# Moving wide normalization steps of layer 0's last two row pairs from VectorE to ScalarE

**Trace summary.** The page is one execution under the profiler, slowest core; times in us unless marked ns, Lnnn a source line. Parts: engine busy times, 40 slices in busy tenths (PEclk is TensorE's granted clock), DMA queues, the critical chain, the costliest instruction groups (busy, mean ns, idle before and its releaser), DMA issues.

```text
span 609.8 us, 11631 instructions; the slowest of 8 cores (607.0 to 609.8 us)
## 1 busy us (share of the span) xinstructions
PE 578.2 (95%) x4557; PEld 198.3 (33%) x4557; DVE 568.9 (93%) x883; ACT 430.0 (71%) x944; POOL 3.7 (1%) x8
## 2 busy tenths in 40 slices
PE   2599999999999998989999799999999999999997
PEld 2424423223323222223332233333332333333235
DVE  5799787999998899999999999999899999999966
ACT  3879969978876659653769854974967769596612
POOL 0000000000000000000000000000000000000001
PEclk9789999999999999989999999999999999999999
DMA  8999999999999954000003000000000000000000
GB/s 232 277 335 340 332 328 341 339 335 343 335 339 334 323 156 139 2 1 2 1 2 123 18 1 2 1 1 2 3 1 1 2 1 1 2 1 2 3 1 11
DMA packets 11292, 76.37 MB, mean 125 GB/s; under 512 B 2073, under 2 KB 2073, under 8 KB 2658
## 3 DMA queue, kind: packets, MB, share of 16 engines
q1 hardware_dynamic: 11234, 75.59, 37.9%
HBM read 75.31 MB, written 0.28 MB: 124 GB/s over the span
## 4 chain that ended last, share of the span: by engine, by line
PE 70%; DVE 19%; DMA 4%; issue 4%; ACT 2%; POOL 0%; DVEq 0%; POOLq 0%; ACTq 0%
PE ps L1546 27%; PE ps L1345 15%; PE ps L1554 13%; DVE T L1010 8%; PE ps L1354 8%; DVE T0s L1010 3%; DMA raw<-in_adj 3%; DVE T L877 3%; DVE x_h L1010 2%; PE ps L1601 1%; DMA x_h<-in_x 1%; PE ps L1375 1%; PE ps L1215 1%; PE ps L1265 1%; ACT pos L382 1%
## 5 line engine op out<-in xcount | busy, mean ns | idle before, releaser
L1010 DVE SCALAR_TENSOR_TENSOR T<-R,th,M 128x512 f32<-128x512 f32 x272 | 183.3, 741 | 0.0
L877 DVE SCALAR_TENSOR_TENSOR T<-r,th,pos 128x1024 f32<-128x1024 f32 x128 | 158.1, 1276 | 13.1 <-PE ps L1354 6.8
L382 ACT ACTIVATE pos<-raw 128x2048 bf16<-128x2048 int32 x64 | 120.8, 1906 | 25.5 <-DMA raw<-in_adj 25.2
L632 ACT ACTIVATE Ws<-h,bt 128x64 f32<-128x64 f32 x512 | 128.9, 337 | 5.6 <-PE ps L1554 4.7
L1345 PE MATMUL ps<-T,wh 128*64 128x512 f32 x512 | 121.0, 608 | 5.7 <-DVE T L877 5.7
L1546 PE MATMUL ps<-T,Ws 128*32 128x512 f32 x1088 | 124.6, 598 | 0.7 <-DVE T L1010 0.7
L1010 DVE SCALAR_TENSOR_TENSOR T0s<-R,th,M 128x512 f32<-128x512 f32 x136 | 93.7, 742 | 0.1
L622 ACT ACTIVATE M<-Mt,onesF 128x512 bf16<-128x512 bf16 x64 | 46.2, 722 | 56.4 <-DVE T L1010 27.8
L1010 DVE SCALAR_TENSOR_TENSOR x_h<-R,th,M 128x512 f32<-128x512 f32 x104 | 70.1, 743 | 2.4 <-ACT M L622 2.4
L1554 PE MATMUL ps<-T,bt 128*32 128x512 f32 x544 | 65.2, 600 | 2.9 <-DVE T L1010 2.9
L1354 PE MATMUL ps<-T,d0e 128*32 128x512 f32 x512 | 64.3, 605 | 1.0 <-DVE T L877 1.0
(11 more groups left out here) (221 smaller groups left out, 338.7 us busy)
## 6 DMA issues: line engine op xcount, KB each, us to landing
raw<-in_adj SPq DMA_DIRECT2D x64, 1024.0 KB, 18.8
R<-row_scores SPq DMA_DIRECT2D x3, 2048.0 KB, 10.0
x_h<-in_x SPq DMA_DIRECT2D x2, 512.0 KB, 6.6
A0s<-in_qkv SPq DMA_DIRECT2D x1, 390.0 KB
bt<-in_a SPq DMA_DIRECT2D x1, 256.0 KB
row_scores<-sT SPq DMA_DIRECT2D x1, 144.0 KB
bt<-in_Pw SPq DMA_DIRECT2D x1, 128.0 KB
out<-res SPq DMA_DIRECT2D x1, 128.0 KB, 2.1
```

The costliest lines, as they stand in the source:

```text
L382: nc.scalar.activation(pos[:, u // 2 % PN, :, u % 2 * CH:(u % 2 + 1) * CH], raw[:, u % RS, :, :], ACT.Relu)\
L632: w = nc.scalar.activation(Ws[:, u, h, :], h0[:, jt, :], ACT.Copy, scale=dd[:, jt, S * H + h:S * H + h + 1])
L877: nc.vector.scalar_tensor_tensor(out=T0[:, num % TS, :], in0=r0[:, p % 2, :], scalar=th0[:, jt:jt + 1], in1=pos[:, (p * NG1 + jt // UJ) % ...
L1010: p = nc.vector.scalar_tensor_tensor(out=T[u][:, h, :], in0=R[g % 2][:, h, :], scalar=th[:, jt, S * H + h:S * H + h + 1], in1=M[:, num % U ...
```

**Starting point.**

- median time: 608.19 us (3 runs; lowest 608.18)
- the profiled execution: 611.6 us; span of its slowest core 609.8 us
- spans of the 8 cores: 607.0 to 609.8 us
- granted TensorE clock, by core: 0.986 to 0.992
- busy PE / DVE / ACT: 578.2 (95%) / 568.9 (93%) / 430.0 us (71%)
- chain that ended last: PE 70%, DVE 19%, DMA 4%, issue 4%, ACT 2%
- adjacency load (64 x 1 MB): DMA share 0.99 up to 200 us, 0.03 from 240 us

**Task.**

```python
def layernorm(x):                       # no affine part, eps 1e-5
    return (x - mean(x)) / sqrt(var(x) + eps)

h = maximum(layernorm(x), 0)
# layer 0: one head
Wh = h @ W
e = leaky_relu((Wh @ a_src)[:, None] + (Wh @ a_dst)[None, :], 0.2)
x = x + elu(softmax(where(adj > 0, e, -9e15), axis=1) @ Wh)
h = maximum(layernorm(x), 0)
# layer 1: 8 heads, edge classes clip(adj, 0, 7), valid where adj >= 0
e = S1[rows, class] + S2[cols, class]
e = where(valid, leaky_relu(e, 0.2), 0)
x = x + (softmax(e, axis=1) @ V).reshape(n, 512) @ Pw + Pb
```

**Patch.** For the last two pairs of layer 0 alone:

- the product of the sums with the reciprocal and the product of the mean with the absent flags go from VectorE (`finish_step` 3 and 4, one operation of 128x512 each) to ScalarE (`pair_finish`, eight operations of 128x64 each);
- the squares are made by ScalarE with accumulation (`pair_square`, eight operations), so that VectorE's sum over them falls away; for pair 3 VectorE made the squares itself before;
- the last step of the normalization (max with 0, times the inverse root) goes from VectorE to ScalarE (`pair_scaled`, eight operations);
- pair 2's inverse root steps (12 operations of 128x8) go from layer 0's tiles 29 and 30 to between the T operations 6 to 17 of layer 1; pair 3's finish, ELU and normalization steps, the score maxima and the transposes go a few places later.

```diff
+            def pair_finish(q):
+                hc = h0[:, q * IB2:(q + 1) * IB2, :]
+                sums = ps[:, 6, :].rearrange("p (b m f) -> p m b f", m=2, f=F)
+                act.wait_ge(rec_ready, q + 1)
+                act.wait_ge(mean_sb, 1)
+                act.wait_ge(h_ready, q)
+                for t in range(IB2):
+                    w = nc.scalar.activation(fin0[:, t, :], whmean[:, :], ACT.Copy, scale=den0[:, 0, t:t + 1])
+                w.then_inc(fin_made, 1)
+                for t in range(IB2):
+                    w = nc.scalar.activation(hc[:, t, :], sums[:, t // IB, t % IB, :], ACT.Copy, scale=den0[:, 2, t:t + 1])
+                w.then_inc(h_mul, 1)
+
+            def pair_scaled(q):
+                t0 = q * IB2
+                act.wait_ge(rr_made, 2 + q - NP + 2)
+                for t in range(t0, t0 + IB2):
+                    w = nc.scalar.activation(h0[:, t, :], h0[:, t, :], ACT.Relu, scale=stat[:, 2, t:t + 1])
+                w.then_inc(ln_done, 1)
+
             def pair_square(q):
+                if q >= NP - 2:
+                    act.wait_ge(ln_cen, q + 3)
+                    for t in range(IB2):
+                        w = nc.scalar.activation(sq1[:, t, :], h0[:, q * IB2 + t, :], ACT.Square,
+                                                 accum_out=stat[:, 0, q * IB2 + t:q * IB2 + t + 1])
+                    w.then_inc(ln_sq, 1)
+                    return
...
                     if p > 0 and g == 4:
+                        if p == NP - 1:
+                            pair_finish(NP - 2)
                         pair_elu(p - 1)
...
                 def wrap_up(jt):                     # ScalarE
+                    if jt == 1:
+                        pair_scaled(NP - 2)
+                    if jt == 3:
+                        pair_finish(NP - 1)
                     if jt == 4:
                         pair_elu(NP - 1)
-                    if jt in (5, 6, 10, 11):
-                        t_out({5: 4, 6: 5, 10: 6, 11: 7}[jt])
+                    if jt == 5:
+                        pair_hT(NP - 2)
+                        pair_square(NP - 1)
+                    if jt in (6, 7, 11, 12):
+                        t_out({6: 4, 7: 5, 11: 6, 12: 7}[jt])
                     if jt == 8:
+                        pair_scaled(NP - 1)
+                    if jt == 9:
                         pair_hT(NP - 1)
...
                 mask(0, 2)
-                pair_hT(NP - 2)
...
             # VectorE, ln_step: for run >= NP the sum (n == 2) and the last step (n == LN_LAST) return at once
             # VectorE, finish_step: for q >= NP - 2 steps 3 and 4 return at once
                 elif n == 5:
+                    if q >= NP - 2:
+                        dve.wait_ge(fin_made, q - NP + 3)
+                        dve.wait_ge(h_mul, q - NP + 3)
...
+            FINISH_AT_LAST, ELU_AT_LAST = {16: (0, 1), 17: (2,), 21: (5,)}, {21: 0, 26: 1}
+            LN_AT_LAST = {26: (0,), 27: (1,)}
...
-                FINISH_AT, LN_AT = {24: 0, 25: 1, 26: 2, 27: 3, 28: 4, 30: 5}, 41
+                FINISH_AT, LN_BEFORE, LN_AT = {24: 0, 25: 1, 26: 2, 34: 5}, 3, 44
                 def wrap_up(p):                      # VectorE
                     if p in FINISH_AT:
                         finish_step(NP - 1, FINISH_AT[p])
-                    if p in (32, 40):
-                        elu_step(NP - 1, 0 if p == 32 else 1)
-                    if LN_AT <= p <= LN_AT + LN_LAST:
-                        pair_ln(NP - 1, p - LN_AT, square=True)
+                    if p in (35, 43):
+                        elu_step(NP - 1, 0 if p == 35 else 1)
+                    if LN_BEFORE + 3 <= p < LN_BEFORE + LN_LAST:
+                        pair_ln(NP - 2, p - LN_BEFORE)
+                    if LN_AT <= p < LN_AT + 2:
+                        pair_ln(NP - 1, p - LN_AT)
+                    if LN_AT + 8 <= p < LN_AT + 5 + LN_LAST:
+                        pair_ln(NP - 1, p - LN_AT - 5)
...
             # the steps of the score maxima at p = 66 go to 70, at 92 to 112 to 100 to 120
             # TensorE: pair_hT(NP - 2) from the end of pass 3 to after tile 4 of layer 1; pair_hT(NP - 1) after tile 8, was 7
```

More of the change, by code:

```diff
@@ L214, in graph_attention_share @@
         rr_made, wh_ps, wh_sb, wh_sa = sem("rr_made"), sem("wh_ps"), sem("wh_sb"), sem("wh_sa")
+        h_mul, fin_made = sem("h_mul"), sem("fin_made")
         h_relu, hsum_ps, hm_sb, mean_ps, mean_half, mean_sb = (sem("h_relu"), sem("hsum_ps"), sem("hm_sb"), sem("mean_ps"),
@@ L767, in _, with ln_step @@
             link = Chain(dve, vstep)
-            def ln_step(n, t0, t1, run, square=False):
+            def ln_step(n, t0, t1, run):
                 s, v, rr, t = (stat[:, m, t0:t1] for m in range(4))
@@ L785, in ln_step @@
                         .then_inc(ln_cen, 1)
+                elif n == 2 and run >= NP:
+                    return
                 elif n == 2:
[L787 to L791, removed]
+                    dve.wait_ge(ln_sq, run + 1)
                     link.mark(nc.vector.tensor_reduce(s, D, AX.X, ALU.add))
                 elif n == 3:
+                    if run >= NP:
+                        dve.wait_ge(ln_sq, run + 1)
                     link.mark(nc.vector.tensor_scalar(v, s, 1.0 / F, EPS, ALU.mult, ALU.add))
@@ L807, in ln_step @@
                     step = nc.vector.scalar_tensor_tensor(out=rr, in0=t, scalar=1.5, in1=rr, op0=ALU.add, op1=ALU.mult)
-                    if n == LN_LAST - 1 and run < 2:
+                    if n == LN_LAST - 1 and (run < 2 or run >= NP):
                         step.then_inc(rr_made, 1)
@@ L811, in ln_step @@
                         link.mark(step)
+                elif n == LN_LAST and run >= NP:
+                    return
                 elif n == LN_LAST:
@@ L891, in finish_step @@
                         dve.wait_ge(h_ready, q)
+                    if q == NP - 1:
+                        dve.wait_ge(fin_made, 1)
                     link.mark(nc.vector.tensor_scalar(absent, dens, 0.0, None, ALU.is_le))
@@ L896, in finish_step @@
                     nc.vector.reciprocal(rec, dn).then_inc(rec_ready, 1)
+                elif n == 3 and q >= NP - 2:
+                    return
+                elif n == 4 and q >= NP - 2:
+                    return
                 elif n == 3:
@@ L921, in elu_step, with pair_ln @@
                                                    op1=ALU.add).then_inc(x_made, 1)
-            def pair_ln(q, n, square=False):
-                ln_step(n, q * IB2, (q + 1) * IB2, q + 2, square)
+            def pair_ln(q, n):
+                ln_step(n, q * IB2, (q + 1) * IB2, q + 2)
             VALUES0_AT = {0: (0, TG), 1: (TG, G8), 4: (G8, 2 * G8)}
@@ L952, in _ @@
                     if p > 0:
-                        for n in FINISH_AT.get(jt, ()):
+                        for n in (FINISH_AT_LAST if p == NP - 1 else FINISH_AT).get(jt, ()):
                             finish_step(p - 1, n)
-                        if jt in ELU_AT:
-                            elu_step(p - 1, ELU_AT[jt])
-                        for n in LN_AT.get(jt, ()):
+                        elu_at = ELU_AT_LAST if p == NP - 1 else ELU_AT
+                        if jt in elu_at:
+                            elu_step(p - 1, elu_at[jt])
+                        for n in (LN_AT_LAST if p == NP - 1 else LN_AT).get(jt, ()):
                             pair_ln(p - 1, n)
@@ L1100, in wrap_up @@
                                                           pb[:, :].unsqueeze(1).to_broadcast([P, IB, F]), ALU.add))
-                    if p == 66:
+                    if p == 70:
                         link.mark(nc.vector.tensor_reduce(bmp[:, 0, H:n * H],
                                                           bt[:, 0:JE, H:n * H].rearrange("p t c -> p c t"), AX.X, ALU.max))
-                    if p == 92:
+                    if p == 100:
                         dve.wait_ge(t_sb, NI)
@@ L1108, in wrap_up @@
                                                           bt[:, JE:NT, cols].rearrange("p t c -> p c t"), AX.X, ALU.max))
-                    if p == 94:
+                    if p == 102:
                         link.after_all()
                         nc.vector.tensor_tensor(bmx[:, cols], bmp[:, 0, cols], bmp[:, 1, cols], ALU.max).then_inc(bm_in, 1)
-                    if p == 97:
+                    if p == 105:
                         dve.wait_ge(bm_tr, 1)
                         link.mark(nc.vector.tensor_reduce(bm8[cols, :], ps[cols, 6, 0:P], AX.X, ALU.max))
-                    if p == 98:
+                    if p == 106:
                         link.after_all()
                         nc.vector.tensor_copy(bmrep[cols, :], bm8[cols, :].to_broadcast([n * H, P])).then_inc(bm_rep, 1)
-                    if p == 108:
+                    if p == 116:
                         dve.wait_ge(bm_ps, 1)
```

(26 more changed lines are left out.)

**After the run.** New time over old: 1.0235, so slower.

The kernel with the change takes 623.13 us, before 608.87 us (the median now of four executions, where the table above had three): a ratio of 1.0235, interval 1.0219 to 1.025. Each median includes one execution in a slower state of the chip; the ratio and its interval leave these out. The kernel is 14 us slower, and the time lies far above the range that was given. The profiled execution took 623.35 us; the spans of its cores go from 612.8 to 621.5 us, before from 607.0 to 609.8 us. The profiled execution before took 611.6 us, 2.7 us more than its median, so the two profiles show 11.75 of the 14 us.

The account below looks back on a forecast made before the run. VectorE was taken to bound the seam between the layers and layer 1's first 16 tiles, TensorE later. Gross 4.8 us less 3.0 gives 1.8, with perhaps 0.7 more 2.5 us: 605.7 us, between 601.5 and 609.5.

Parts of the forecast that it names:

- time won at the seam is passed on to the end: Between the layers and in layer 1's first 16 tiles VectorE bounds; time won there lets TensorE start its full stretch sooner.
- the sum: Whole kernel: 4.8 us gross less 3.0 us of VectorE standing, plus perhaps 0.7 us from earlier products, 2.5 us won.
- each wide operation taken away: VectorE loses operations of about 0.68 us: 3.4 us for pair 3 in layer 1, 1.4 us for pair 2 at layer 0's end.
- the bursts of ScalarE: ScalarE has room in total, but its added work comes at set times, so VectorE stands twice, 3.0 us together.
- The strongest way to the other side: ScalarE so far behind that staged values reach TensorE late at several tiles, each wait kept: 612 us; no separate chance given.
- ScalarE's prices: ScalarE's 64-column operations: 0.25 us each, 4.0 us for a finish of 16, 2.0 us for 8 squares or 8 scalings.
- Where VectorE would stand: VectorE waits about 1.5 us at layer 1's opening, after pair 2's later squares, and 1.5 us for pair 3's late finish.
- Pair 2's first two products: Layer 0, where the adjacency load still sets the pace: removing them from VectorE counts for little, perhaps 0.7 us.

**Why the prediction was wrong.**

A gain of 2.5 us was forecast, 605.7 us; the kernel came out 14 us slower, 623.13 us, a ratio of 1.0235. The main cause is the distance between TensorE and VectorE in the chain of the maxima of layer 1's scores, in which TensorE transposes and spreads what VectorE then takes up. The change moved TensorE's steps of it two tiles later and VectorE's only one. VectorE then waited at each step for TensorE to finish the tile just handed over, 2.70 and 4.51 us on the slowest core, after 3.06 us for the last scores, and TensorE ran dry in between; tiles 12 to 15 of layer 1 took 32.87 us where they had taken 22.59 (medians of the cores), 9.4 us of it with VectorE idle. With TensorE's four steps (the last two score products and the two transposes) put one tile earlier in the changed kernel, and nothing else touched, the ratio to the kernel before fell from 1.0235 to 1.0047. With the two transposes put one tile later in the kernel before, and nothing else, it rose to 1.0092. What was left of the loss came from the place of pair 2's finish on ScalarE (last point below).

- **What bounds the kernel** ("time won at the seam is passed on to the end"). Held, and for losses too: from tile 16 to the end the kernels before and after and the variants take 281.1 to 282.3 us (medians of the cores), whatever came before. The 10.3 us of four tiles had nowhere to be made good.
- **The step that failed: the sum.** It had a term for each wide operation taken away and for the bursts of ScalarE, and none for the steps that "go a few places later"; they were put at nothing without a reason. Such a move has no duration of its own, but it changes which tile an engine waits for. Here it cost some 9.6 us in four tiles (10.3 less a step of 0.6 that the move itself put there). The change itself told it: TensorE's two transposes went from after tiles 10 and 11 to after tiles 12 and 13, VectorE's steps behind them eight operations later, which are one tile.
- **The strongest way to the other side** was put as a ScalarE so far behind that staged values come late, 612 us. The side was the right one to name, the mechanism was not: on the slowest core ScalarE was busy 18.94 of the 40 us in which the time was lost, and with all its new work in place the loss went when TensorE's steps moved.
- **ScalarE's prices** (0.25 us an operation; 4.0 us a finish; 2.0 us the squares) were about right: finish operations are 333 and 307 ns long and 16 of them, from the first start to the last end, took 3.6 us; eight squares with their accumulator reads of 186 ns took 2.0 us. The Trainium skill (ScalarE: Activation LUTs, "What ACT_TABLE_LOAD costs") puts an operation at 186 ns, 93 ns more for a pointer operand and 0.833 ns a column, and lets neighbours overlap by some 93 ns; that makes an estimate of 332 ns for 64 columns. This trace agrees with 333 ns for the half of the finish that reads the mean; the half that reads TensorE's sums took 307.
- **Where VectorE would stand**: 1.5 us at layer 1's opening, 1.5 us for the finish of pair 3. Measured on the slowest core: 1.0 and 0.8 us, a little less than forecast.
- **Pair 2's first two products** ("count for little" because the adjacency load sets the pace, perhaps 0.7 us won). The ground was right and the conclusion missed its other half: what ScalarE does there queues behind casts that wait for the load. VectorE stood 5.62 us for the finish on the slowest core, and layer 1's first tile started 19.7 us after the last adjacency block had landed, 16.7 us before. With TensorE's four steps a tile earlier and the finish put ahead of the last casts as well, the ratio went from 1.0047 to 0.9943, and 0.9943 x 608.87 = 605.4 us. That is the total that was forecast, once two places in the order are mended that the forecast had not looked at. It wins 2.3 us ahead of layer 1 (14.4 us from the last landing to tile 0) and 0.5 us from tile 0 to 16; whether each term of the sum was right by itself is not shown.

On six of the eight cores TensorE's clock also fell after these waits, on the slowest core to means of 0.59 and 0.73 of full speed in two stretches of 5 us, partly at 1.2 GHz and partly at 2.4. A core whose clock stayed at 1.00 lost 8.35 us in the same tiles. The slowest lost 11.16, and the 2.81 us between them stand in VectorE's third wait, 4.51 us against 1.69; the first two are equal on all cores. The Trainium skill (Trainium Architecture — The Big Picture, "What this means for kernel authors") says that "PE runs at 1.2 or 2.4 GHz depending on recent activity"; the rows agree in that the fall on the slowest core comes behind idle times of TensorE of 1.47 and 1.92 us. On the two other cores the same idle times were followed by no fall.

**What to carry to other kernels.**

When steps of a chain between engines are moved, write down for each handoff which tile the producer has just ended and which the consumer is in, before and after. Here handoffs at a distance of two tiles cost no wait; at one, VectorE waited 0.8 to 4.5 us at each, and TensorE ran dry behind it. And work given to an engine with room in total takes its place in that engine's order: look at what stands just ahead of it, a load above all, before its duration.

**What the runs showed of the hardware.**

An operation of ScalarE with accumulation is followed by a read of the accumulator of 186 ns, an instruction of its own; yet eight pairs took 2.03 us (227.23 to 229.26 us), about as long as the eight operations of 64 columns without one in the finish (2.00 us). The square itself is 242 ns long, where such an operation, with a scale per partition, is 333.
